# Expert attention in a 64-step stream: reordered step, q summed on GpSimd, the choice of experts in small parts, two banks for the output projection

### Which function is being tuned?

```python
def _L1_ffn_ref(x, Wq, Wkv, Ws, Wd, Wo):
    H, E, DH, K = (8, 5, 64, 3)
    ...
    b, t, _ = x.shape
    scale = DH ** (-0.5)
    ss = jax.nn.sigmoid(x @ Ws).reshape(b, t, H, E)
    sd = jax.nn.sigmoid(x @ Wd).reshape(b, t, H, E)
    ms = _topk_mask(ss, K)
    md = _topk_mask(sd, K)
    ss_g = ss * ms
    sd_g = sd * md
    q5 = (x @ Wq).reshape(b, t, H, E, DH)
    kv = (x @ Wkv).reshape(b, t, 2, H, E, DH)
    k5, v5 = (kv[:, :, 0], kv[:, :, 1])
    q = jnp.einsum('bthed,bthe->bhtd', q5, sd_g)
    k = jnp.einsum('bthed,bthe->bhtd', k5, ss_g)
    v = jnp.einsum('bthed,bthe->bhtd', v5, ss_g)
    attn = jax.nn.softmax(jnp.einsum('bhid,bhjd->bhij', q * scale, k), axis=-1)
    out = jnp.einsum('bhij,bhjd->bihd', attn, v)
    o5 = jnp.einsum('bthd,dm->bthm', out, Wo).reshape(b, t, H, E, DIM)
    return jnp.einsum('bthem,bthe->btm', o5, md)
```

### Which lines change?

VectorE no longer sums q over its experts: the weights of q lie experts-outermost, its products too, and GpSimd adds the five parts in three operations (256, 128 and 128 elements a partition) between the low parts of a step and `route`. VectorE's reduction keeps k alone. The choice for pair 1 goes ahead of the stream; that for pairs 2 and 3 becomes 15 small operations each, one at the end of each of steps 0 to 29. In a step, TensorE makes its first pair of projections before the turning of the kept blocks and the subtraction after the second pair; ScalarE rounds the rest (`act_rest`) after the second exponential; VectorE normalises ahead of the third pair of products. The output projection takes banks 6 and 7 in turn, with a copy of `z_t` for each.

```diff
         scratch = sb("scratch", [P, 6 * 2 * ED])
-        qk_product = scratch[:, 0:4 * 2 * ED].rearrange("p (t k h c e) -> p t k h c e", t=2, k=2, h=2, e=E)
+        q_product = scratch[:, 0:2 * 2 * ED].rearrange("p (t h e c) -> p t h e c", t=2, h=2, e=E)
+        k_product = scratch[:, 2 * 2 * ED:4 * 2 * ED].rearrange("p (t h c e) -> p t h c e", t=2, h=2, e=E)
         v_product = scratch[:, 4 * 2 * ED:6 * 2 * ED].rearrange("p (t h c e) -> p t h c e", t=2, h=2, e=E)
...
-        spare, last_ps = core.ps[6:8], core.ps[7]
+        spare, last_bank = core.ps[6:8], lambda k: core.ps[6 + k % 2]
...
             def turn_out(k, tile):
                 pe.wait_ge(z_ready, STEPS - 2 * T + tile + 1)
-                if k:
-                    pe.wait_ge(y_added, k)
+                if k >= 2:
+                    pe.wait_ge(y_added, k - 1)
                 else:
                     pe.wait_ge(product_ready, first(STEPS) // 2)
                 for i, n in enumerate(ROWS_OUT):
-                    ins = nc.tensor.transpose(last_ps[0:n, i * P:(i + 1) * P], z[:, tile, i * P:i * P + n], core.ident[:])
+                    ins = nc.tensor.transpose(last_bank(k)[0:n, i * P:(i + 1) * P], z[:, tile, i * P:i * P + n], core.ident[:])
                 ins.then_inc(zt_full, 1)
...
                 if unit + 1 == UNITS and t > 2:
                     project_out(*done_in(t - 1)[1])
+                beside(0)
                 hs.transpose(pe, j)
                 for k, tile in finishing[0:1]:
                     turn_out(k, tile)
-                beside(0)
-                hs.subtract(pe, j)
                 if j:
                     hs.values(pe, j - 1, 0)
                 beside(1)
+                hs.subtract(pe, j)
                 for k, tile in finishing[0:1]:
                     project_out(k, tile)
...
                     hs.act_exp(act, j + 1, 0)
                 for k, tile in finishing[0:1]:
                     place_out(k)
-                hs.act_rest(act, j)
                 if not last:
                     hs.act_hi(act, j + 1, 0)
                 if t == 0 and unit:
                     hs.act_split_values(act, unit, (v_ready, (unit + 1) * T))
                 if not last:
                     hs.act_exp(act, j + 1, 1)
-                    hs.act_hi(act, j + 1, 1)
+                hs.act_rest(act, j)
                 if t in (2, 6) and unit + 1 < UNITS:
                     for i in range(2):
                         place(unit + 1, t // 4 * 2 + i, core.ps[i])
+                if not last:
+                    hs.act_hi(act, j + 1, 1)
                 for k, tile in finishing[1:2]:
...
+            def sum_queries(tile):
+                unit, t = tile // T, tile % T
+                if t in (0, 4) and unit:
+                    pool.wait_ge(qk_full, unit * 4 - 2 + t // 2)
+                pool.wait_ge(product_ready, (last_of(tile, 0) + 1) // 2)
+                part = q_product[:, tile % 2]
+                step(g.tensor_tensor(part[:, :, 0:2], part[:, :, 0:2], part[:, :, 2:4], ALU.add))
+                step(g.tensor_tensor(part[:, :, 0], part[:, :, 0], part[:, :, 1], ALU.add))
+                g.tensor_tensor(tok[:, 0, t], part[:, :, 0], part[:, :, 4], ALU.add).then_inc(q_ready, 1)
+
+            for tile in range(LEAD - 1):
+                sum_queries(tile)
             for j in range(STEPS):
-                unit, t = j // T, j % T
                 for h in range(2):
                     hs.pool_lo(pool, j, h)
+                if j + LEAD - 1 < TOTAL:
+                    sum_queries(j + LEAD - 1)
                 if j:
                     route(j - 1)
...
+            def choose_part(pair, k):
+
+                pairs, tiles = (pair,), range(2 * T)
+                if k < 4:
+                    compare(pairs, tiles, k)
+                elif k < 8:
+                    step.wait()
+                    count_losses(pairs, tiles, k - 4)
+                elif k < 12:
+                    count_beaten(pairs, tiles, k - 8)
+                elif k == 12:
+                    settle(pairs, tiles)
+                elif k == 13:
+                    limit(pairs, tiles)
+                else:
+                    keep(pairs, tiles)
 
             def apply_gates(n, bank):
 
                 tile, kind, _ = kind_of(n)
                 dve.wait_ge(proj_full, n + 2)
                 if tile >= 2:
-                    dve.wait_ge(tok_ready if kind < 2 else v_ready, tile - 1)
+                    dve.wait_ge((q_ready, k_ready, v_ready)[kind], tile - 1)
                 row = 2 * row_of(tile)
-                v.tensor_tensor(qk_product[:, tile % 2, kind] if kind < 2 else v_product[:, tile % 2],
-                                core.banks[:, bank:bank + 2, 0:ED].rearrange("p h (c e) -> p h c e", e=E),
-                                gate[:, tile // (T * BATCH), 1 if kind == 0 else 0, row:row + 2, :].unsqueeze(2).to_broadcast([P, 2, D, E]),
-                                ALU.mult).then_inc(product_ready, 1)
+                own = gate[:, tile // (T * BATCH), 1 if kind == 0 else 0, row:row + 2, :]
...
+                src = core.banks[:, bank:bank + 2, 0:ED]
+                if kind == 0:
+                    v.tensor_tensor(q_product[:, tile % 2], src.rearrange("p h (e c) -> p h e c", e=E),
+                                    own.unsqueeze(3).to_broadcast([P, 2, E, D]), ALU.mult).then_inc(product_ready, 1)
+                else:
+                    v.tensor_tensor((k_product if kind == 1 else v_product)[:, tile % 2], src.rearrange("p h (c e) -> p h c e", e=E),
+                                    own.unsqueeze(2).to_broadcast([P, 2, D, E]), ALU.mult).then_inc(product_ready, 1)
 
...
-            def sum_tile(tile):
+            def sum_keys(tile):
                 unit, t = tile // T, tile % T
                 if t in (0, 4) and unit:
                     dve.wait_ge(qk_full, unit * 4 - 2 + t // 2)
-                dve.wait_ge(product_ready, (last_of(tile, False) + 1) // 2)
-                v.tensor_reduce(tok[:, :, t].rearrange("p k h c -> p k (h c)"),
-                                qk_product[:, tile % 2].rearrange("p k h c e -> p k (h c) e"), AX.X, ALU.add).then_inc(tok_ready, 1)
...
-            choose((0,), range(T), range(E - 1))
-            keep((0,), range(T))
+            choose((0,), range(T))
             for tile in range(T):
                 apply_gates(4 * tile, 0)
                 if tile:
-                    sum_tile(tile - 1)
+                    sum_keys(tile - 1)
                 apply_gates(4 * tile + 2, 2)
-            sum_tile(T - 1)
+            sum_keys(T - 1)
             dve.wait_ge(gates_ready, CHUNKS)
-            choose((0,), range(T, 2 * T), range(E - 1))
-            keep((0,), range(T, 2 * T))
+            choose((0,), range(T, 2 * T))
...
-                    sum_tile(tile - 1)
+                    sum_keys(tile - 1)
                 else:
                     hs.dve_split_values(dve, 0)
+                    choose((1,), range(2 * T))
...
-                beside(2)
                 if j:
                     hs.dve_normalise(dve, j - 1)
+                beside(2)
                 if j + LEAD < TOTAL:
-                    sum_tile(j + LEAD)
+                    sum_keys(j + LEAD)
                 for k, tile in finishing[1:2]:
                     add_out(k, tile)
-                if j < E - 1:
-                    choose(range(1, PAIRS), range(2 * T), (j,))
-                elif j == E - 1:
-                    keep(range(1, PAIRS), range(2 * T))
+                if j < 30:
+                    choose_part(2 + j // 15, j % 15)
...
-    give("ex_w", _np.stack([inner(a) for a in (inputs["L1_ffn_Wq"], wkv[:, :half], wkv[:, half:])]))
+    give("ex_w", _np.stack([_np.asarray(inputs["L1_ffn_Wq"]), inner(wkv[:, :half]), inner(wkv[:, half:])]))
```

More of the change, by code:

```diff
@@ L2163, in expert_attention_stage @@
         mask = sb("mask", [P, PAIRS, 2, 2 * TILES, E])
-        beats = [sb(f"beats{e}", [P, 6 * 2 * TILES, E - 1 - e]) for e in range(E - 1)]
-        lost = sb("lost", [P, 6 * 2 * TILES, E - 1])
+        beats = [sb(f"beats{e}", [P, 2 * 2 * TILES, E - 1 - e]) for e in range(E - 1)]
+        lost = sb("lost", [P, 2 * 2 * TILES, E - 1])
         scratch = sb("scratch", [P, 6 * 2 * ED])
-        qk_product = scratch[:, 0:4 * 2 * ED].rearrange("p (t k h c e) -> p t k h c e", t=2, k=2, h=2, e=E)
+        q_product = scratch[:, 0:2 * 2 * ED].rearrange("p (t h e c) -> p t h e c", t=2, h=2, e=E)
+        k_product = scratch[:, 2 * 2 * ED:4 * 2 * ED].rearrange("p (t h c e) -> p t h c e", t=2, h=2, e=E)
         v_product = scratch[:, 4 * 2 * ED:6 * 2 * ED].rearrange("p (t h c e) -> p t h c e", t=2, h=2, e=E)
@@ L2171, in expert_attention_stage @@
         z = sb("z", [P, TILES, ED])
-        z_t = sb("z_t", [P, 3, P])
+        z_t = sb("z_t", [P, 2, 3, P])
         hs = HeadStream(core, ctx, tag, sums=5)
@@ L2182, in expert_attention_stage @@
         product_ready = sem("product_ready")
-        tok_ready = sem("tok_ready")
```

(73 more changed lines are left out.)

### What does the profiler show before the change?

One profiled execution on the slowest core, in us unless ns is written; L12 is line 12 of the kernel. 1 busy time (PEld: TensorE's weight loads), 2 busy tenths in 40 slices (PEclk: granted clock), 3 DMA queues, 4 the chain that ended last, 5 costly groups with the idle time before them and its releaser, 6 DMA issues. The chain is left out here.

```text
span 2792.3 us, 55544 instructions
## 1 busy us (share of the span) xinstructions
PE 2415.4 (87%) x21310; PEld 1550.2 (56%) x21310; DVE 2030.8 (73%) x3560; ACT 1517.5 (54%) x2069; POOL 1631.0 (58%) x1348
## 2 busy tenths in 40 slices
PE   6787686896999999999778999998697789999986
PEld 3555544643667667666545655555434456555554
DVE  7998455445777777776688888886386888888862
ACT  4222122322888888888435655556362255666663
POOL 1888100001999999999315677777500156777775
PEclk9999788987999999999899999999898999999998
DMA  1000000002889988999414444445401145444454
GB/s 43 1 1 1 0 23 13 1 22 65 151 152 156 162 153 154 159 159 150 111 30 79 92 92 95 95 95 99 86 1 60 28 77 95 92 92 91 92 103 78
DMA packets 763815, 226.70 MB, mean 81 GB/s; under 512 B 745992, under 2 KB 754696, under 8 KB 763552
## 3 DMA queue, kind: packets, MB, share of 16 engines
q1 hardware_dynamic: 763552, 223.16, 42.9%
HBM read 20.70 MB, written 1.05 MB: 8 GB/s over the span
## 5 line engine op out<-in xcount | busy, mean ns | idle before, releaser
L2274 PE MATMUL banks<-g_w,normed_t 128*128 128x320 f32 x1536 | 506.8, 456 | 72.4 <-DVE g_scratch L2525 69.8
L1575 POOL TENSOR_TENSOR g_p_lo<-g_p,g_p_hi 128x512 bf16<-128x512 f32 (+1 forms) x256 | 418.8, 1656 | 176.3 <-ACT g_p_hi L1559 145.8
L1764 DVE TENSOR_REDUCE at_negmax<-banks 128x1 f32<-128x1024 f32 x256 | 301.6, 1220 | 154.1 <-PE banks L1676 154.1
L2525 DVE TENSOR_TENSOR g_scratch<-banks,g_gate 128x640 f32<-128x640 f32 x384 | 314.2, 821 | 133.0 <-PE banks L2274 131.7
L2274 PEld LDWEIGHTS banks<-g_w,normed_t 128*128 128x128 f32 x1536 | 267.3, 193 | 184.5 <-DVE g_scratch L2525 111.2
L1741 POOL TENSOR_TENSOR at_p_lo<-at_p,at_p_hi 128x640 bf16<-128x640 f32 x256 | 355.4, 1402 | 13.3 <-ACT at_p_hi L1729 11.6
L1552 ACT ACTIVATE g_p<-banks,g_negmax 128x1024 f32<-128x1024 f32 x256 | 286.2, 1118 | 118.7 <-DVE g_negmax L1588 114.5
L2460 POOL TENSOR_TENSOR g_routed<-g_o,g_mask 128x640 f32<-128x640 f32 x128 | 161.1, 1259 | 303.7 <-DVE g_o L1597 303.5
L1588 DVE TENSOR_REDUCE g_negmax<-banks 128x1 f32<-128x1024 f32 x256 | 309.8, 1215 | 27.0 <-PE banks L1499 26.7
L1722 ACT ACTIVATE at_p<-banks,at_negmax 128x1024 f32<-128x1024 f32 x256 | 285.4, 1115 | 6.3 <-DVE at_negmax L1764 6.3
L1499 PE MATMUL banks<-g_k_t,g_q 64*128 64x512 f32 x1024 | 258.0, 623 | 26.7 <-ACT g_k_t L2401 14.0
(11 more groups left out here) (410 smaller groups left out, 5970.6 us busy)
## 6 DMA issues: line engine op xcount, KB each, us to landing
at_swapped<-at_crossed SPq DMA_DIRECT2D x128, 128.0 KB, 2.8
g_w<-in_ex_w SPq DMA_DIRECT2D x2, 2880.0 KB, 11.5
f_w<-in_W SPq DMA_DIRECT2D x2, 1024.0 KB, 5.7
at_rope<-in_rope SPq DMA_DIRECT2D x1, 2048.0 KB, 10.0
at_t_hi<-at_p_hi SPq DMA_TRANSPOSE x128, 3.6
at_t_lo<-at_p_lo SPq DMA_TRANSPOSE x128, 3.6
g_t_hi<-g_p_hi SPq DMA_TRANSPOSE x128, 4.0
g_t_lo<-g_p_lo SPq DMA_TRANSPOSE x128, 3.8
```

The source lines that it names most:

```text
L1575: self.nc.gpsimd.tensor_tensor(self.part(self.p_lo, j, h), self.p[:, j % 2, h, 0:self.WIDTH[h]], self.part(self.p_hi, j, h), ALU.subtract) ...
L1764: self.nc.vector.tensor_reduce(self.negmax[:, j % 2, h:h + 1], self.core.banks[:, first:first + 2, :], AX.XY, ALU.max, negate=True).then_i ...
L2274: nc.tensor.matmul(out[:, 0:ED], core.xt[:, at:at + P], w[:, kind * H + tile // (T * BATCH) * 2 + h, :], start=True, stop=True).then_inc(p ...
L2525: v.tensor_tensor(qk_product[:, tile % 2, kind] if kind < 2 else v_product[:, tile % 2], core.banks[:, bank:bank + 2, 0:ED].rearrange("p h ...
```

### What were the times without the change?

| what | value |
|---|---|
| median time | 2792.57 us |
| profiled execution: time, span | 2794.09 us, 2792.3 us |
| busy over the span | PE 87%, DVE 73%, ACT 54%, POOL 58% |
| the first run of the stage, 1388.5 to 1987 us | PE 537.9, DVE 483.5, ACT 334.6, POOL 376.0 us |
| its stretch 1540 to 1600 us | PE 58.1, DVE 51.6, ACT 36.9, POOL 37.8 us |
| its stretch 1950 to 2000 us | PE 39.3, DVE 15.0, ACT 26.2, POOL 34.6 us |
| the second run of the stage, 2152.5 to 2791 us | PE 558.6, DVE 495.2, ACT 340.1, POOL 388.2 us |
| TensorE's granted clock, both runs of the stage | 0.98 of full speed |
| a step away from the turning of q and k (DVE's maxima at 1531.73 and 1539.91 us) | 8.18 us |
| waits inside it | DVE on PE 0.30 and 0.71, PE on DVE 0.19, PE weight loads on a DMA about 0.4 us |
| each of the last steps (maxima at 1954.56, 1963.45, 1972.35, 1981.23 us) | 8.9 us |

### Did it help?

Change in run time: -1.8%.

The changed kernel takes 2742.34 us (median of 4; 2736.01 to 2744.24) against 2792.7 us before; the ratio is 0.9819 with a 95% interval of 0.9803 to 0.9835, so it is faster, by about 50 us. The profiled execution took 2743.55 us with a span of 2741.8 us, 50.5 us under that of before.

A forecast was written before the change was run, and what follows sets the result against it. TensorE was taken as the bound in the stream, busy 58.1 of 60 us. Gains of 10, 4, 8 and 4 us make 26 a run, 52 in all: 2742 us, 8 in 10 between 2716 and 2770.

The forecast's parts named there:

- the 14.7 us of steps 0 to 5: Steps 0 to 5 of the stream, without the choice of experts, fall towards 8.5 us each: 14.7 us less a run.
- fits into VectorE's idle time: Strewn over 30 steps, the choice for two pairs fits into VectorE's idle time, about 1 us a step plus the sum's gain.
- making the choice for pair 1 there: Ahead of the stream, the choice for pair 1 costs some 4.5 us, leaving net 10 us gained from the choice.
- the shorter reduction: VectorE's reduction falls from 1476 to 811 ns, 0.67 us a tile; over 11 tiles ahead of the stream, 4 us less.
- has one addition less: In steps 6 to 31 route has one addition less, GpSimd needs 7.8 us, and the gain stands: 26 x 0.3 = 8 us.
- GpSimd's pace: From step 32 on a step costs GpSimd 8.5 us, so there is no gain there.
- The three additions of q: On GpSimd, at about 2.2 ns an element plus 0.15 us each, the three sums take about 1.7 us.
- The order: Reordering puts work between a product and its waiting projection, giving back at most TensorE's gaps, 0.2 to 0.3 us a step.
- Two banks instead of one for the output projection: The last eight steps, 8.9 us each, wait for one another through one bank; two banks give 4 us.
- The strongest rival: Small GpSimd additions cost 0.86 us each, steps from 32 on become 9.4 us long: 2797 us; slower was given 0.04.

### Why was the prediction right in its sum, and where its steps were not?

The main cause of the 50 us is that VectorE was relieved of the sum of q: it set the pace ahead of the stream (busy 45.1 of 51.0 us there before) and, with the choice of experts beside that sum, in the first half of the stream. The kernel before with only the choice of experts strewn took 2787.6 us, 3.5 us less than before and within the uncertainty. With the sum of q on GpSimd and the two banks added to that it took 2759.9 us, 27.7 us less (about 4 of them from step 53 on, where the two banks act), and with the new order too 2742.3 us, 17.6 us less. From the other side, the changed kernel with q summed on VectorE again took 2778.7 us, 36 more. Of the 50.5 us between the spans, 33.6 lie in steps 0 to 5 of the two runs of the stage (66.13 and 63.87 us before, 48.20 after), and 26.8 of these came already with the choice alone, but it cost 13 us again in steps 6 to 31 and 11 ahead of the stream. Undone one by one, the four parts cost 13.6 us (choice), 36.3 us (sum of q), 17.6 us (order) and 11.6 us (two banks), 79 us together against 50 gained: they lean on each other, and no part has a price of its own.

- The forecast was 2742 us, the time 2742.3. That the two agree this closely is partly luck, since terms that were too large met others that were too small. A run of the stage was to give 14 us up to step 5 and gave 17.0 and 16.7; 8 us in steps 6 to 31 and gave 4.0 and 4.8; nothing in steps 32 to 52 and gave 4.0 and 0.4; 4 us from step 53 on and gave 0.9 and 2.6. Two slips of the sum worked against each other as well: 2792.6 - 52 is 2740.6 and not 2742, and the 14.7 us of steps 0 to 5 were counted for both runs although the second one spends 63.87 us there and not 66.13.
- Without the choice in them, steps 0 to 5 were to give 14.7 us a run, down to the length of the later steps. They gave 17.9 and 15.7, since the plain step itself became shorter too.
- Step that held only in part: that the strewn choice for two pairs "fits into VectorE's idle time (about 1 us a step, plus what the sum gives back)". The idle time of before does not take it: strewn alone, 8.2 us of these operations lengthened steps 6 to 31 by 6.6 and 6.3 us. That idle time lay in waits of 0.30 and 0.71 us for TensorE's projections, not at the end of the step, where the small operations stand and where the next maximum follows at once. In the changed kernel it nearly fits: 12.7 and 13.2 us of them stand in steps 6 to 31, and with the choice put back into steps 0 to 4 these steps were only 2.1 and 2.7 us shorter. What makes the room is likely the 0.66 us that the reduction lost at just that place (1476 ns to 818), but it does so with the new order above all: q summed on VectorE again made steps 6 to 31 13.5 us longer in the changed kernel, while with the order of before the two kernels with the choice strewn, q on VectorE and q on GpSimd, differ there by only 3.0 and 2.7 us. Why the new order needs that room more was not followed up.
- Ahead of the stream, making the choice for pair 1 there was to cost 4.5 us and the shorter reduction to give 4. Undoing the first showed 7.8 and 6.0 us, undoing the second 4.8 and 6.6. Both were sized too small, and the difference, +0.9 and -1.0 us, is as forecast.
- Step that failed: that in steps 6 to 31 GpSimd's spreading of a result (`route`) has one addition less, so that the gain stands there. The second addition is missing only in the first 16 steps; the profile before counts 48 of it for 64 steps. GpSimd's cycle thus filled from step 16 on, not from 32, and steps 6 to 31 gave 4.0 and 4.8 us instead of 8.
- GpSimd's pace was seen, and its cycle was mis-sized by little: 8.5 us forecast, 8.34 measured. The three additions of q took 0.73 + 0.46 + 0.46 = 1.65 us against 1.7 forecast (2.2 ns an element and 0.15 us each, as the prediction has it, would be 1.58). Steps 32 to 52, forecast without gain, gave 4.0 and 0.4 us. That GpSimd is the pace was shown by cutting the sum to its last addition, which leaves three experts out of q: 2718.9 us, and steps 16 to 52 went from 8.43 to 8.15 us on average in the first run.
- The order was to give back TensorE's gaps, 0.2 to 0.3 us a step. With the order alone put back the kernel took 2759.9 us and the plain step 8.04 to 8.11 us; with the new order it is 7.77 where nothing else holds it. So the order is worth 0.27 to 0.34 us in a plain step, about as forecast, and the rest of the 0.41 us under the 8.18 of before comes with the other parts. In steps 6 to 31 part of what the order gives has another source: with the old order the small operations of the choice collide with GpSimd more often and take 5.8 and 5.3 us more there.
- Two banks instead of one for the output projection were to give 4 us a run over before, from eight steps of 8.9 us each. Steps 53 to 61 and what follows gave 0.9 and 2.6. Only steps 59 to 61 took 8.89 us before (steps 56 to 58 took 7.82, 6.87 and 9.15), and two banks made them 8.38. In each run one step from 53 to 61 also came out about 2 us longer than elsewhere (9.05 us for 6.75, 10.07 for 8.38), which was not followed up. In the new order one bank would have been worse than before, 10.47 us a step against 8.89, and most of the 11.6 us that two banks bring to the changed kernel makes that good.
- The strongest rival, small additions that cost GpSimd 0.86 us each whatever their size, did not come about: 128 elements took 0.46 us, 256 took 0.73. The Trainium skill, GPSIMD Engine Reference, section 3.1, has 4497 ns for an addition of 2048 elements; by that an estimate of 2.2 ns an element, and the runs here agree: (0.73 - 0.46) us / 128 = 2.1 ns, plus about 0.2 us fixed.

### What carries over to other kernels?

Idle time inside a step does not take in small work that stands elsewhere: put at the end of a step, in front of the operation that starts the next chain, 8.2 us of it lengthened the steps by 6.6 us (the same work put where the wait is was not run). When work moves to an engine with room, add up that engine's whole cycle for every phase of the loop, by the counts in the rows and not by the loop's halves: here GpSimd's 8.34 us became the pace over 38 of 64 steps and ate part of the gain. Undo parts from the finished kernel as well as adding them to the old one: 3.5 us and 13.6 us are both true prices of the same choice.

### What did the runs show of the hardware?

Most of the small operations of the choice read two tensors in SBUF and write one there, and their length depended on what GpSimd was doing. In the run with the choice alone, then in the changed kernel, then in the one with q on VectorE (timelines of VectorE and GpSimd):

```profile
1523.14 0.42 DVE L2507 TENSOR_TENSOR g_mask<-g_mask,g_beats 128x256 f32<-128x256 f32 x1
...
1523.25 1.03 POOL L2464 TENSOR_TENSOR g_z<-g_routed 128x320 f32<-128x320 f32 x1
```

```profile
1513.58 0.86 POOL L2466 TENSOR_TENSOR g_z<-g_routed 128x320 f32<-128x320 f32 x1
...
1513.67 1.06 DVE L2522 TENSOR_TENSOR g_mask<-g_mask,g_beats 128x256 f32<-128x256 f32 x1
```

```profile
1530.61 3.36 POOL L1575 TENSOR_TENSOR g_p_lo<-g_p,g_p_hi 128x512 bf16<-128x512 f32 x2 [0.24 <-POOL g_z L2465]
```

The Trainium skill, SBUF — State Buffer, "Who interferes with whom", has this as a rule: a VectorE instruction with two SBUF inputs and a GpSimd instruction that reads SBUF lock each other out for a whole instruction, whichever starts first, and a `tensor_reduce` never takes part. The traces agree in each of these cases. It has a part in the 36 us that q summed on VectorE costs in the changed kernel: there six of the seven such operations in steps 0 to 10 were 0.4 to 1.0 us longer than in the run with the choice alone. In all, the thirty operations of a run of the stage took 10.3 us in the run with the choice alone, 16.2 and 16.8 in the changed kernel, 22.4 and 21.4 with q on VectorE, and 22.4 with the order of before. Of the 36 us, for both runs of the stage together, that makes some 6 and 5 us at most for the longer operations themselves; the part was not run by itself.
